# Grouping the inner pairs of a field block in one group and a half, with another field order

### What is the reference?

```python
z = e.mean(axis=2)
A = relu(relu(z @ se_w1.T) @ se_w2.T)
v = e * A[:, :, None]
def _bilinear(t, bl_W, bl_b):
    vi, vj = t[:, I_IDX, :], t[:, J_IDX, :]
    p = (einsum('bpe,pef->bpf', vi, bl_W) + bl_b) * vj
    return p.reshape(t.shape[0], -1)
concat_p = concatenate([_bilinear(e, bl_W, bl_b), _bilinear(v, bl_W, bl_b)], axis=1)
h = _bn_relu(concat_p @ w1 + b1, g1, be1)
h = _bn_relu(h @ w2 + b2, g2, be2)
out = sigmoid((h @ w3 + b3).squeeze(1))
```

### What does the change do?

The six pairs inside a block take one group and a half. An inner group holds four of them in two parts, and its block must have been swapped. A mixed group holds the other two of each of two neighbouring blocks, in two parts; it multiplies with a new buffer, mix, into which two copies bring the halves of the two blocks. That makes 69 groups and 78 parts. The fields come in another order, users follow it, the steps of preparation sit at other groups, and the next chunk's first stack is asked for inside the chunk before. The pair weights are padded to 80 tiles.

```diff
@@ -34,17 +34,24 @@
 SPREAD_SLOTS = 2
-ROWS_AT = ((8, 24, 54), (8, 30, 56), (14, 40, 58))
-HIDDEN_AT = (58, 60, 62)
+ROWS_AT = ((8, 22, 50), (8, 26, 52), (12, 36, 54))
+HIDDEN_AT = (54, 56, 58)
 HIDDEN_APART = 2
-GATES_AT = ((63, 64, 65), (65, 66, 67), (67, 68, 69))
-FIRST_SPLIT_AT = (68, 69, 71)
-
-SPLIT_AT = {6: 1, 18: 2, 30: 3, 42: 4, 57: 5}
+GATES_AT = ((59, 60, 61), (61, 62, 63), (63, 64, 65))
+FIRST_SPLIT_AT = (63, 65, 66)
+SPLIT_AT = {6: 1, 22: 2, 34: 3, 45: 4, 54: 5}
+MIX_AT = (3, 25, 56)
 HIGH_LEAD = 5
 def plan_groups(F):
     nb = F // FIELDS_PER_BLOCK
     first = [i * F - i * (i + 1) // 2 for i in range(F)]
@@ -54,44 +61,55 @@
     groups, placed, tiles = [], [], 0
-    def full_groups(i):
+    def full(i):
         nonlocal tiles
         for J in range(i // 4 + 1, nb):
             for q in range(4):
                 placed.append((pair(i, 4 * J + q), tiles, q, len(groups)))
-            groups.append((J, [(i, tiles)], True))
+            groups.append(((J,), [(i, tiles)], "full"))
             tiles += 1
-    for I in range(nb):
+    def inner(I):
+        nonlocal tiles
+        i0 = 4 * I
+        for q in (1, 2, 3):
+            placed.append((pair(i0, i0 + q), tiles, q, len(groups)))
+        placed.append((pair(i0 + 2, i0 + 3), tiles + 1, 0, len(groups)))
+        groups.append(((I,), [(i0, tiles), (i0 + 2, tiles + 1)], "inner"))
+        tiles += 2
+    def mixed(I):
+        nonlocal tiles
+        i1, k1 = 4 * I + 1, 4 * I + 5
+        for q, p in ((2, pair(i1, i1 + 1)), (3, pair(i1, i1 + 2))):
+            placed.append((p, tiles, q, len(groups)))
+        for q, p in ((0, pair(k1, k1 + 1)), (1, pair(k1, k1 + 2))):
+            placed.append((p, tiles + 1, q, len(groups)))
+        groups.append(((I, I + 1), [(i1, tiles), (k1, tiles + 1)], "mixed"))
+        tiles += 2
+    for I in range(0, nb, 2):
         i0, i1, i2, i3 = range(4 * I, 4 * I + 4)
-        full_groups(i0)
-        full_groups(i1)
-        if I == nb - 2:
-
-            full_groups(i2)
-            full_groups(i3)
-        x_group = (I, [(i0, tiles), (i1, tiles + 1)], False)
-        y_group = (I, [(i1, tiles + 2), (i2, tiles + 3)], False)
-        first_tile, tiles = tiles, tiles + 4
+        k0, k1, k2, k3 = range(4 * I + 4, 4 * I + 8)
         if I < nb - 2:
-            x_at = len(groups)
-            groups.append(x_group)
-            full_groups(i2)
-            y_at = len(groups)
-            groups.append(y_group)
-            full_groups(i3)
-        elif I == nb - 2:
-            x_at, y_at = len(groups), len(groups) + 1
-            groups += [x_group, y_group]
+            full(i0)
+            full(i2)
+            inner(I)
+            full(i3)
+            full(i1)
+            mixed(I)
+            full(k1)
+            full(k0)
+            full(k2)
+            inner(I + 1)
+            full(k3)
         else:
-            y_at, x_at = len(groups), len(groups) + 1
-            groups += [y_group, x_group]
-        for q, j in ((1, i1), (2, i2), (3, i3)):
-            placed.append((pair(i0, j), first_tile, q, x_at))
-        placed.append((pair(i1, i3), first_tile + 1, 0, x_at))
-        placed.append((pair(i1, i2), first_tile + 2, 2, y_at))
-        placed.append((pair(i2, i3), first_tile + 3, 3, y_at))
-    return groups, placed, tiles
+            for i in (i3, i0, i2, i1):
+                full(i)
+            inner(I)
+            mixed(I)
+            inner(I + 1)
+    return groups, placed, -(-tiles // W_PIECES) * W_PIECES
 def lay_out(F, E, bl_W, bl_b, w1, se_w1, se_w2, b1, g1, be1, w2, b2, g2, be2, w3, b3):
@@ -145,13 +163,16 @@
     NG = len(groups)
     NPAIR = NB // 2
-    users = sorted({i for _, parts, _ in groups for i, _ in parts})
+    users = []
+    for _, parts, _ in groups:
+        users += [i for i, _ in parts if i not in users]
     NU = len(users)
     first_of_field = {i: min(g for g, (_, parts, _) in enumerate(groups) if i in [a for a, _ in parts]) for i in users}
     last_of_field = {i: max(g for g, (_, parts, _) in enumerate(groups) if i in [a for a, _ in parts]) for i in users}
-    last_full_of_block = {J: max([g for g, (b, _, f) in enumerate(groups) if b == J and f], default=None)
+    last_full_of_block = {J: max([g for g, (b, _, kind) in enumerate(groups) if J in b and kind == "full"], default=None)
                           for J in range(NB)}
-    last_of_block = {J: max(g for g, (b, _, _) in enumerate(groups) if b == J) for J in range(NB)}
+    last_of_block = {J: max(g for g, (b, _, _) in enumerate(groups) if J in b) for J in range(NB)}
+    mixed_groups = [g for g, (_, _, kind) in enumerate(groups) if kind == "mixed"]
     plain_steps = [("group", g) for g in range(NG)]
@@ -216,6 +237,7 @@
         Q = sb("Q", [PARTS, Q_SLOTS, 2, CB])
         HL = sb("HL", [PARTS, 2, 2, 2, CB], F32R)
         stack = sb("stack", [PARTS, STACK_SLOTS, 2, CB], F32R)
+        mix = sb("mix", [PARTS, 2, CB])
         nat = sb("nat", [PARTS, NAT_BLOCKS, TB, PARTS])
         a_stack = sb("a_stack", [PARTS, CB], F32R)
         H = sb("H", [PARTS, 2, CB])
@@ -303,6 +325,7 @@
         hi_ready, lo_ready = sem("hi_ready"), sem("lo_ready")
         stack_in = [sem(f"stack_in{s}") for s in range(STACK_SLOTS)]
         swapped = [sem(f"swapped{J}") for J in range(NB)]
+        mixed_in = sem("mixed_in")
         y_done, q_done, q_free = sem("y_done"), sem("q_done"), sem("q_free")
         halves_moved, h_ready, stats_taken = sem("halves_moved"), sem("h_ready"), sem("stats_taken")
         stat1, sd1, norm1, act1_done = sem("stat1"), sem("sd1"), sem("norm1"), sem("act1_done")
@@ -393,17 +416,33 @@
                 where = ev_slot(J, n)
                 sp.dma_start(EV[0:E, where, :, :], EV[3 * E:4 * E, where, :, :]).then_inc(swapped[J], 16)
+            def mix_blocks(P, n):
+                sp.wait_ge(vn_ready, n * NPAIR + P + 1)
+                done = n * len(mixed_groups) + P
+                if done:
+                    sp.wait_ge(q_done, (n * NG + mixed_groups[P - 1] if P else (n - 1) * NG + mixed_groups[-1]) + 1)
+                for half, J in ((0, 2 * P + 1), (1, 2 * P)):
+                    sp.dma_start(mix[half * 2 * E:(half + 1) * 2 * E, :, :],
+                                 EV[2 * E:4 * E, ev_slot(J, n), :, :]).then_inc(mixed_in, 16)
             low_at = {J: g for g, J in SPLIT_AT.items()}
+            build_stack(users[0], 0)
             for n in range(NCH):
-                for i in users[0:4]:
+                for i in users[1:4]:
                     build_stack(i, n)
                 swap(0, n)
                 for g in range(NG):
+                    for P in range(NPAIR):
+                        if g == MIX_AT[P]:
+                            mix_blocks(P, n)
                     for i in users[4:]:
                         freed = last_of_field[users[users.index(i) - STACK_SLOTS]] + 1 if users.index(i) >= STACK_SLOTS else 0
                         if g == max(low_at[i // 4], freed):
                             build_stack(i, n)
+                    if n < NCH - 1 and g == FIRST_SPLIT_AT[n]:
+                        build_stack(users[0], n + 1)
                     for J in range(1, NB):
                         if g == max(low_at[J], last_full_of_block[J] + 1):
                             swap(J, n)
@@ -774,12 +813,13 @@
                                         HL[:, J % 2, :, 0, :].bitcast(F32), ALU.subtract).then_inc(lo_ready, 1)
             def multiply(g, slot, n):
-                J, parts, full = groups[g]
-                is_y = not full and parts[0][0] % FIELDS_PER_BLOCK == 1
-                if full:
-                    dve.wait_ge(vn_ready, n * NPAIR + J // 2 + 1)
-                elif not is_y:
-                    dve.wait_ge(swapped[J], (n + 1) * 16)
+                blocks, _, kind = groups[g]
+                if kind == "full":
+                    dve.wait_ge(vn_ready, n * NPAIR + blocks[0] // 2 + 1)
+                elif kind == "inner":
+                    dve.wait_ge(swapped[blocks[0]], (n + 1) * 16)
+                else:
+                    dve.wait_ge(mixed_in, (n * len(mixed_groups) + blocks[0] // 2 + 1) * 2 * 16)
                 dve.wait_ge(y_done, n * NG + g + 1)
                 at = n * NG + g
                 if at >= Q_SLOTS:
@@ -787,11 +827,10 @@
                 else:
                     for c in range(W_PIECES):
                         dve.wait_ge(pairW_in[c], 64)
-
-                part = slice(2 * E if is_y else 0, PARTS)
-                nc.vector.scalar_tensor_tensor(out=Q[part, at % Q_SLOTS, :, :], in0=Y[slot][part],
-                                               scalar=pair_bias[part, g:g + 1],
-                                               in1=EV[part, ev_slot(J, n), :, :], op0=ALU.add, op1=ALU.mult
+                second = mix[:] if kind == "mixed" else EV[:, ev_slot(blocks[0], n), :, :]
+                nc.vector.scalar_tensor_tensor(out=Q[:, at % Q_SLOTS, :, :], in0=Y[slot][:],
```

(2 more changed lines are left out.)

### What does the profiler show before the change?

One profiled execution on the slowest core, in us unless ns is written; L12 is line 12 of the kernel. 1 busy time (PEld: TensorE's weight loads), 2 busy tenths in 40 slices (PEclk: granted clock), 3 DMA queues, 4 the chain that ended last, 5 costly groups with the idle time before them and its releaser, 6 DMA issues. The chain is left out here.

```text
span 604.2 us, 7082 instructions
## 1 busy us (share of the span) xinstructions
PE 533.2 (88%) x2578; PEld 227.4 (38%) x2578; DVE 466.4 (77%) x430; ACT 74.6 (12%) x83; POOL 291.6 (48%) x296
## 2 busy tenths in 40 slices
PE   4686464999999999999999799999997799999983
PEld 1232122444444444444444334344443344444430
DVE  4796345787887988878889687887888599898862
ACT  3411121101002011000002011000020100000014
POOL 5777772477777777777777755770000000000000
PEclk9977786999999999999999899999999799999996
DMA  6777857634425555444265444542651665236510
GB/s 162 187 169 148 156 195 196 158 80 102 128 63 142 138 145 138 100 104 129 59 144 140 115 110 102 126 101 70 141 128 30 148 140 113 63 86 149 128 28 1
DMA packets 47376, 71.93 MB, mean 119 GB/s; under 512 B 14131, under 2 KB 21739, under 8 KB 46191
## 3 DMA queue, kind: packets, MB, share of 16 engines
q1 hardware_dynamic: 38126, 66.76, 45.7%
q0 software_dynamic: 9216, 4.74, 4.3%
HBM read 14.56 MB, written 0.01 MB: 24 GB/s over the span
## 5 line engine op out<-in xcount | busy, mean ns | idle before, releaser
L792 DVE SCALAR_TENSOR_TENSOR Q<-Y,pair_bias,EV 128x1024 f32<-128x1024 f32 (+1 forms) x288 | 356.2, 1279 | 82.4 <-PE Y L484 53.2
L440 POOL DMA_INDIRECT nat<-in_emb,xs x288 | 290.1, 1007 | 112.1 <-issue 86.9
L498 PE MATMUL sums<-Q,mlpW 128*64 128x512 f32 x1152 | 271.6, 604 | 0.0
L484 PE MATMUL Y<-stack,pairW 128*128 128x512 f32 x672 | 191.8, 420 | 22.6 <-DMA stack<-HL 11.9
L484 PEld LDWEIGHTS Y<-stack,pairW 128*128 128x128 f32 x672 | 119.5, 192 | 128.7 <-issue 73.0
L498 PEld LDWEIGHTS sums<-Q,mlpW 128*64 128x64 f32 x1152 | 73.8, 137 | 145.7 <-issue 132.5
L552 PE MATMUL Y<-HL,mlpW 125*32 125x512 bf16 x576 | 42.9, 461 | 21.2 <-DVE HL L743 21.2
L652 ACT CAST HL<-EV 128x1024 fp32r<-128x1024 f32 x24 | 25.1, 1048 | 216.6 <-DMA stack<-HL 189.1
L552 PEld LDWEIGHTS Y<-HL,mlpW 125*32 125x32 bf16 x576 | 16.1, 113 | 47.1 <-DVE HL L743 29.9
L743 DVE TENSOR_SCALAR HL<-Q,H 125x2048 bf16<-125x2048 f16 x48 | 33.1, 751 | 0.9 <-PE Y L552 0.8
L773 DVE TENSOR_TENSOR HL<-EV,HL 128x1024 fp32r<-128x1024 f32 x24 | 29.2, 1215 | 0.0
(11 more groups left out here) (50 smaller groups left out, 68.1 us busy)
## 6 DMA issues: line engine op xcount, KB each, us to landing
stack<-HL SPq DMA_DIRECT2D x368, 128.0 KB
nat<-in_emb,xs POOLq DMA_INDIRECT x288
mlpW<-in_mlp_weights SPq DMA_DIRECT2D x4, 1152.0 KB, 9.5
EV<-EV SPq DMA_DIRECT2D x24, 128.0 KB, 2.5
mlpW<-in_emb SPq DMA_DIRECT2D x6, 500.0 KB
pairW<-Q SPq DMA_DIRECT2D x8, 336.0 KB, 9.6
pairW<-EV SPq DMA_DIRECT2D x8, 336.0 KB, 14.9
EV<-in_pair_weights SPq DMA_DIRECT2D x1, 1344.0 KB, 15.9
```

Of the source, the lines that this page charges most:

```text
L440: nc.gpsimd.indirect_dma_start(nat[:, nat_slot(J, n), t, r * E:(r + 1) * E], None, emb, bass.IndirectOffsetOnAxis(ap=xs[:, n * TB + t, f:f ...
L484: mm = nc.tensor.matmul(Y[slot][:, s, :], pairW[:, tile * PARTS:(tile + 1) * PARTS], stack[:, field_at(i, n)[1], s, :], start=(k == 0), st ...
L498: mm = nc.tensor.matmul(acc(n)[s * M1:(s + 1) * M1, :], mlpW[:, g, s, :], Q[:, where, s, :], start=(g == 0), stop=(g == NG - 1))
L792: nc.vector.scalar_tensor_tensor(out=Q[part, at % Q_SLOTS, :, :], in0=Y[slot][part], scalar=pair_bias[part, g:g + 1], in1=EV[part, ev_slot ...
```

### How fast was the old version?

| what | value |
|---|---|
| median of three runs | 610.54 us |
| profiled execution, its own time | 606.23 us |
| its span | 604.2 us |
| TensorE matmuls busy | 533.2 us (88%) |
| VectorE busy | 466.4 us (77%) |
| ScalarE busy | 74.6 us (12%) |
| L484, products, x672 | 191.8 us |
| L498, sums, x1152 | 271.6 us |
| L792, multiply, x288 | 356.2 us |
| granted TensorE clock, mean | 0.95 |

### Faster or slower?

The edit saved 5.4% of the run time.

The kernel takes 576.91 us (median of four runs, 575.80 to 577.46) against 609.75 us before; the ratio is 0.9459, with a 95% interval of 0.943 to 0.9489. The profiled execution took 577.46 us with a span of 575.7 us, 28.5 us shorter than the span of before.

A forecast was written before the change was run, and what follows sets the result against it. TensorE was taken to bound the kernel from first group to last. From 610.5 us, 23 us for fewer groups and parts and 10 us at the borders were subtracted, giving 577 us, range 568 to 590.

The forecast's parts named there:

- The price of the counts, 23 us: Per chunk, 3 groups at 1.44 us and 3 second parts at 0.47 us fewer: 5.7 us of TensorE, 23 over four.
- TensorE, not VectorE, sets the pace: All groups: TensorE takes 1.44 us a group; VectorE loses three 1279 ns multiplies per chunk, staying below at 1.28 us a group.
- The copies into mix cost nothing: Six added copies per chunk, on queues asked long before the mixed group needs them, were counted as nothing.
- 10 us from the border and the new order: Between chunks: about 15 us lost in all to stack waits, lower clock and refilling, of which 10 us come back.
- the slot of the next chunk's first field comes free earlier: At the border, the new order frees the slot of the next chunk's field 0 at group 62.
- its stack is asked for earlier: At the border, the stack of the next chunk's field 0 is requested two or so groups earlier.
- The swap held up in the queue: Second and third border: block 5's swap queues behind a stack taking 2.53 us to issue; last inner group can wait 2 to 3 us.

### Why was the prediction right in its sum, and which step missed?

The main cause of the gain is less work on TensorE, which sets the pace: three groups and three second parts fewer in each chunk. With the group and part counts of before put back inside the new order, zero weights in the surplus parts, the kernel took 597.10 us; with the new counts it takes 576.91 us. That is 20.2 of the 32.8 us between the medians of before and after; 8.8 us come from the timing of the border and 2.1 us from the rest of the order. The 1.7 us that these leave is the distance of before's own two medians, 609.75 us beside the kernel after and 608.04 us beside the experiments, so the share of the counts may be up to 22 us.

The profiled executions of these two kernels differ by 18.5 us (spans of 575.7 and 594.2 us). Of that, 15.7 us lie in the four chunks, and 3.2 us ahead of them: the first product starts at 99.37 us with the new counts and at 102.55 us with the old ones. The prediction had no term for that. Whether the smaller table of pair weights, 80 tiles instead of 84, makes it or only scatter stays open, as the kernel before, with 84 tiles, started at 100.02 us.

The prediction added 23 us for the counts and 10 us for the border and came out at 577 us. That it met 576.91 us to 0.1 us is luck: the counts were put about 3 us too high, and the border, the order and the medians of before made up for it.

- **The price of the counts, 23 us: right for a group and a part, 2.8 us too high in all.** The prediction took 1.44 us for a group and 0.47 us for a further part from the steps of the chain, and let all of it shorten the kernel. In the last chunk, which ends in no border, the counts alone saved 6.00 us where the sum gave 5.7; the new field order cost 0.69 us there, so the whole change saved 5.31 us. In the second and third chunk the counts saved 2.04 and 2.34 us in place of 5.7: at the borders, part of what they save becomes a wait (5.9 us for a stack and 9.8 us for a swap, against 1.2 and 4.6 us with the old counts). Zero second parts put back into six groups of each chunk, with no further multiply, cost 10.3 us by the medians where the price gave 11.3; in the traces they lengthen the chunks by 7.0 us. Taking each mixed group apart into two cost 9.9 us where it gave 11.6.
- **TensorE, not VectorE, sets the pace: right.** The zero parts add no work to VectorE, and still cost 10.3 us by the medians and lengthen the chunks of the trace by 7.0 us. The prediction read this from the chain that ended last, which before the change is given only from 466 us on; it is the zero parts that show it for the chunks. The Trainium skill, in "Perfetto Trace Analysis", section "Identifying the Most-Contended Engine", warns that the busy share of matmuls is no good measure of how near TensorE is to its limit, and counts the busy share of weight loads among the better ones. That share is 37% here, beside VectorE at 78%, and would by itself point to VectorE; the zero parts decide for TensorE.
- **The copies into mix cost nothing: right.** The mixed multiplies waited 4.2 us in all and the last thing they waited for was a product. The kernel that has neither mix nor its copies was slower by about what its additional groups cost.
- **10 us from the border and the new order: right in size, wrong in its mechanism.** With the old timing of gates, hidden layer, first split and stack request in the new order, the kernel took 605.93 us, with the new timing 597.10: 8.8 us. Another 2.1 us (608.04 - 605.93) come from the rest of the order, by a cause that stays open. The prediction gave two reasons: the slot of the next chunk's first field comes free earlier, and its stack is asked for earlier. Both missed. With the request alone put back behind the last swap the kernel took 577.22 us, no slower within the noise. With the new order, and so the earlier free slot, but the old timing, TensorE's waits for a stack were 11.6 us, as before the change (11.9 us). What sets the moment is the end of the first split on VectorE: before the change the copies of the stack left 0.02 us after it at the second border and 0.03 us at the third, so slot and request were ready by then. The gain of the border is thus the earlier split, with the gates ahead of it. With the old counts it let the copies leave 5.2 us before TensorE ran out of other work instead of 1.1 us. Whether an earlier split gains as much in the old field order, where the slot is in use until group 68 of 72, was not run.
- **The swap held up in the queue: right, and larger.** The prediction put a wait of 2 to 3 us on the last inner group at the second and third border. They were 3.40 and 3.80 us, and the first border, which was left out, has one of 2.63 us. The 2.52 us of issuing four copies are not all of it, as the request also stands at the head of the queue until the split has ended. Counted from the start of the chunk's last products, the swap was issued after 5.67 and 6.79 us with the early request, and after 1.98 and 1.90 us without it. The early request trades one wait for another: waits for a stack 5.9 us with it and 8.5 without, waits for a swap 9.8 and 0.6. The Trainium skill, in "DMA: Bandwidth & Descriptors", section "Queues, rings and completion order", says that an engine takes the descriptors of a ring in ring order. The first border agrees: with six copies of stacks issued just ahead of the swap, its multiply started 4.74 us after the issue of the swap, and 2.93 us after it where the first stack of the next chunk went behind it. At the second and third border, with four copies just ahead, it started 3.15 and 2.36 us after it, so there the delay lies mostly before the issue.
- **Why less came at the borders of the final kernel than with the old counts.** The chunks with a border are 2.5, 0.6 and 1.9 us shorter than with the mixed groups taken apart, the one without a border 3.66 us. So about 6 us (3 x 3.66 - 5.0) of what mixing saves is given back at the borders, by one trace of each kernel. That fits the one group fewer that is left after the first split, and the longer waits there: 5.9 us for a stack and 9.8 us for a swap, against 2.7 and 5.7 us with the mixed groups taken apart. A final kernel with a still earlier split was not run.

### What carries over to other kernels?

Where a chain repeats a few steps, price a removed piece by the difference of two steps that differ in just that piece, and check the engine that sets the pace by adding zero work of the same shape to it alone. In a queue that is worked off in order, asking early for one thing delays what stands behind it: look at which of the two is needed first. If a copy leaves at the moment its data are ready, move what makes the data ready rather than the request. When work between a preparation and its use is removed, the preparation has to move ahead by as much, or part of the saving turns into a wait.

### What did the runs show of the hardware?

A wait at a border can cost more than its length, through TensorE's clock. Stretches of the kernel after (stretch, its length, busy us of TensorE, its weight loads, VectorE, ScalarE and GpSimd; then the granted clock, the DMA share and GB/s):

```profile
209.00:221.00 12.00, 10.79 (x46) 4.29 (x46) 8.63 (x9) 1.74 (x2) 8.95 (x11) 1.00 0.92 214
325.00:331.00 6.00, 2.86 (x12) 1.27 (x8) 2.60 (x3) 0.00 (x0) 4.47 (x6) 0.86 0.85 206
331.00:337.00 6.00, 6.00 (x16) 1.73 (x15) 2.89 (x3) 0.41 (x1) 4.48 (x6) 0.57 0.90 227
337.00:343.00 6.00, 5.54 (x23) 2.23 (x22) 5.62 (x6) 1.33 (x2) 4.49 (x5) 1.00 0.33 71
```

At the first border TensorE idled 1.2 us in 12 and kept its full clock. At the second it worked 2.86 of 6 us, and the granted clock of the next 6 us was 0.57, so mostly at the lower level: there three groups' sums took 5.11 us instead of 2.79, which adds 2.3 us to waits of 1.72 and 1.42 us. The Trainium skill, in "TensorE: Matmul & The Clock Gate", Part 1, names two levels of the clock, 1.2 and 2.4 GHz, set by how busy the engine has been. The trace agrees: the sums take 1.83 times as long in that stretch. In the kernel with the old counts and the new order, whose second border has a wait of 0.66 us, the sums behind it took 2.79 us. The length of a wait alone does not decide it. At the third border TensorE waited 3.70 us for a stack both in the kernel after and in the kernel with the request put back. In the first the granted clock from 448.4 to 451.4 us was 0.56, and the next three groups' products took 3.06 us; in the second the clock was 1.00 from 448 to 452 us, and they took 1.63 us.
